# Six second-half score products summed on VectorE, their collects in one batch behind the first output tiles, one own value sum

**Profiler page.** One profiled execution on the slowest core, in us unless ns is written; L12 is line 12 of the kernel. 1 busy time (PEld: TensorE's weight loads), 2 busy tenths in 40 slices (PEclk: granted clock), 3 DMA queues, 4 the chain that ended last, 5 costly groups with the idle time before them and its releaser, 6 DMA issues.

```text
span 84.1 us, 1572 instructions; the slowest of 8 cores (83.1 to 84.1 us)
## 1 busy us (share of the span) xinstructions
PE 79.3 (94%) x570; PEld 70.9 (84%) x570; DVE 62.6 (74%) x97; ACT 43.3 (51%) x106; POOL 57.1 (68%) x64
## 2 busy tenths in 40 slices
PE   4999879999999999999999999999999999999970
PEld 4776769999999998899999998897787888888860
DVE  2054514865695799795999899787999999986780
ACT  6243299448669353299526767624340075648000
POOL 0000079999999979946989999999880389890000
PEclk9999999999999999999999999999999999999999
DMA  0969999899978987549995400000000899000085
GB/s 8 254 171 239 290 299 330 192 222 226 226 253 274 355 288 225 186 57 207 318 242 214 125 0 0 0 0 0 12 0 0 107 207 182 2 0 0 17 304 178
DMA packets 7447, 13.07 MB, mean 155 GB/s; under 512 B 912, under 2 KB 1296, under 8 KB 7440
## 3 DMA queue, kind: packets, MB, share of 16 engines
q1 hardware_dynamic: 6912, 11.93, 49.7%
q0 software_dynamic: 528, 1.05, 7.4%
HBM read 11.93 MB, written 1.05 MB: 154 GB/s over the span
## 4 chain that ended last, share of the span: by engine, by line
PE 81%; DMA 9%; SPq 2%; POOL 2%; DVE 1%; issue 1%; ACT 1%
PE ps_q L351 26%; PE ps_k L351 25%; DMA raw<-in_wk 9%; PE ps_o L412 4%; PE ps_k L447 4%; PE ps_k L451 4%; PE ps_k L448 4%; PE ps_o L447 2%; PE ps_q L448 2%; PE ps_q L447 2%; PE ps_o L451 2%; PE ps_o L448 2%; PE ps_q L451 2%; POOL wk_lo L801 2%; PE ps_s L423 1%; SPq L312 1%
## 5 line engine op out<-in xcount | busy, mean ns | idle before, releaser
L801 POOL TENSOR_TENSOR wk_lo<-raw,wk_hi 128x512 fp32r<-128x512 f32 x7 | 9.1, 1305 | 10.6 <-ACT wk_hi L516 10.6
L671 DVE SCALAR_TENSOR_TENSOR value_terms_apart<-keys,key_to_value,ps_s 128x768 f32<-128x768 f32 x12 | 12.0, 1006 | 0.1
L351 PE MATMUL ps_k<-x_hi,wk_hi 128*128 128x258 f32 (+1 forms) x64 | 10.8, 288 | 0.7 <-ACT x_hi L523 0.4
L651 DVE SCALAR_TENSOR_TENSOR score_terms_apart<-ps_q,biases,keys 128x768 f32<-128x768 f32 x8 | 8.1, 1015 | 3.8 <-PE ps_q L351 3.0
L351 PE MATMUL ps_k<-x_hi,wk_lo 128*128 128x258 f32 (+1 forms) x64 | 10.6, 285 | 0.3 <-DVE wk_lo L622 0.2
L351 PE MATMUL ps_q<-x_hi,wq_hi 128*128 128x256 f32 x64 | 10.7, 286 | 0.0
L351 PE MATMUL ps_k<-x_lo,wk_hi 128*128 128x258 f32 (+1 forms) x64 | 10.6, 284 | 0.0
L351 PE MATMUL ps_q<-x_hi,wq_lo 128*128 128x256 f32 x64 | 10.5, 284 | 0.0
L540 ACT ACTIVATE keys<-ps_k,neg_cond_key 128x257 f32<-128x257 f32 (+1 forms) x16 | 7.6, 475 | 5.5 <-PE ps_k L351 5.5
L351 PE MATMUL ps_q<-x_lo,wq_hi 128*128 128x256 f32 x64 | 10.4, 281 | 0.0
L801 POOL TENSOR_TENSOR wo_lo<-raw,wo_hi 128x512 fp32r<-128x512 f32 x8 | 10.3, 1297 | 0.1
(11 more groups left out here) (106 smaller groups left out, 168.2 us busy)
## 6 DMA issues: line engine op xcount, KB each, us to landing
raw<-in_wk SPq DMA_DIRECT2D x8, 256.0 KB, 5.9
raw<-in_wq SPq DMA_DIRECT2D x8, 256.0 KB, 5.8
raw<-in_wv SPq DMA_DIRECT2D x8, 256.0 KB, 6.7
raw<-in_wo SPq DMA_DIRECT2D x8, 256.0 KB, 4.5
x_raw<-in_xT SPq DMA_DIRECT2D x4, 264.0 KB, 5.7
raw<-in_x SPq DMA_DIRECT2D x4, 256.0 KB, 3.7
raw<-in_bo POOLq DMA_DIRECT2D x1, 1024.0 KB, 10.3
out<-raw SPq DMA_DIRECT2D x3, 256.0 KB, 2.2
```

What stands on the lines that cost most here:

```text
L351: mm = pe.matmul(dst, stat[a](k), mov[b](k), start=(a, b, k) == (0, 0, 0), stop=(a, b, k) == last)
L651: dve.scalar_tensor_tensor(dst, each_tap(ps_q[n % 2][:, 0:HALF]), bq[:, c:c + 1], window(c, h), ALU.add, ALU.mult).then_inc(score_term_rea ...
L671: dve.scalar_tensor_tensor(dst, window(c, h).rearrange("p j (b n) -> p b n j", b=2), key_to_value[:, c:c + 1], alpha, ALU.add, ALU.mult).t ...
L801: pool.tensor_tensor(w_lo[w][:, c, :], raw_slot(item), w_hi[w][:, c, :].bitcast(F32), ALU.subtract).then_inc(w_low_pool, 1)
```

**Starting point.**

| | before |
|---|---|
| time, median of 3 runs | 85.86 us (85.26 to 85.89) |
| profiled execution, its time | 85.92 us |
| its span on the slowest core | 84.1 us (the cores: 83.1 to 84.1 us) |
| granted TensorE clock | 0.999 to 1.000 on every core |
| PE busy | 79.3 us (94%), 570 matmuls |
| DVE busy | 62.6 us (74%), 97 instructions |
| ACT busy | 43.3 us (51%) |
| POOL busy | 57.1 us (68%) |

**Task.**

```python
# x: (4, 1024, 512), ax: (4, 512); 16 heads of 64 channels; three taps around each token and one condition row
q = (x @ WQ_w + WQ_b).reshape(Bx, Lx, nh, d)
k = (x @ WK_w + WK_b).reshape(Bx, Lx, nh, d)
ak = (ax @ WK_w + WK_b).reshape(Bx, 1, nh, d)
av = (ax @ WV_w + WV_b).reshape(Bx, 1, nh, d)
pad_k = jnp.pad(k, ((0, 0), (1, 1), (0, 0), (0, 0)))
k_shift = jnp.stack([pad_k[:, t:Lx + t] for t in range(3)], axis=3)
K = jnp.concatenate([akb, k_shift], axis=3)      # akb, avb: ak, av for every token
V = jnp.concatenate([avb, k_shift], axis=3)
scores = jnp.einsum('blhd,blhjd->blhj', q, K) / jnp.sqrt(jnp.float32(d))
alphas = jax.nn.softmax(scores, axis=-1)
att = jnp.einsum('blhj,blhjd->blhd', alphas, V).reshape(Bx, Lx, nh * d)
return x + att @ WO_w + WO_b
```

**Change tried.** VectorE sums six of the second half's score products instead of three; the collects of the second half (three instead of six) stand in one batch behind the fourth output matmul group, instead of two batches. The order of the first half's output groups changes: two more of the second tile stand ahead of the second spread, and none between the second half's. Since the sum takes both banks of `ps_o01` for longer, the PSUM copies of the first half's high parts move to `ps_k[1]` (five of them), and the keys from chunk 2 of the second half on all use `ps_k[0]`. Of the second half's value sums VectorE makes one (chunk 7) instead of two (0 and 7), GpSimd seven instead of six. Only the last chunk of the last tile is split over two banks.

```diff
@@ -83,25 +83,25 @@
 
 LAST_COLS = (slice(0, C // 2), slice(C // 2, C))
 
-LAST_CS = (NC - 2, NC - 1)
+LAST_CS = (NC - 1,)
 
 
 SUMMED = 7
 FIRST_COLLECTS = 1 + NC - SUMMED
 
-SECOND_SUMMED = 3
+SECOND_SUMMED = 6
 SECOND_COLLECTS = 1 + NC - SECOND_SUMMED
-SECOND_SLOTS = (0, 1, 2, 3, 1, 2, 0, 3)
+SECOND_SLOTS = (0, 1, 2, 1, 2, 1, 2, 3)
 
 
 POOL_COND = [4, 5, 6, 7]
 DVE_COND = [c for c in range(NC) if c not in POOL_COND]
 
 
-DVE_SUMS = [(1, 0), (1, NC - 1)]
-
-
-FIRST_COPIES = [(0, c) for c in range(4)]
+DVE_SUMS = [(1, NC - 1)]
+
+
+FIRST_COPIES = [(0, c) for c in range(5)]
 LATER_COPIES = [(0, 5)] + [(1, c) for c in range(NC)]
 COPIES = FIRST_COPIES + LATER_COPIES
 
@@ -188,7 +188,7 @@
         high_alpha = [ps_o0[h][:, (TAPS + 2) * GT:(2 * TAPS + 2) * GT].rearrange("p (j n) -> p j n", j=TAPS)
                       for h in range(2)]
         cond_row = ps_o0[1]
-        high_copy = {hc: (ps_o0[0] if hc in FIRST_COPIES else ps_q[1][:])[:, 0:HALF] for hc in COPIES}
+        high_copy = {hc: (ps_k if hc in FIRST_COPIES else ps_q)[1][:, 0:HALF] for hc in COPIES}
 
         alpha = ps_s[:].rearrange("p (b n) -> p b n", b=2)[:, :, 0:TAPS * P].rearrange("p b (n j) -> p b n j", j=TAPS)
 
@@ -268,6 +268,10 @@
 
             return (SUMMED, SECOND_SUMMED)[h]
 
+        def key_bank(n):
+
+            return ps_k[n % 2 if n < NC + 2 else 0]
+
         def score_slot(h, c):
 
             return score_term[SECOND_SLOTS[c] if h else c % S_SLOTS]
@@ -376,9 +380,9 @@
                 if (h, c) == (1, 0):
                     before.append(((0, 1, 0), second_x_low_ready, 1))
                 if n >= 2:
-                    pe.wait_ge(k_ready, n - 1)
+                    pe.wait_ge(k_ready, n - 1 if n < NC + 3 else n)
                 cols = slice(0, XCOLS) if h == 0 else slice(1, HALF + 1)
-                dst = ps_k[n % 2][:, 0:XCOLS if h == 0 else HALF]
+                dst = key_bank(n)[:, 0:XCOLS if h == 0 else HALF]
                 mm, ended = three_passes(dst, weights("k", c), tokens(h, cols), before, ks, **order)
                 if ended:
                     mm.then_inc(k_done, 1)
@@ -441,7 +445,7 @@
                     pe.wait_ge(w_hi_ready, SPLIT.index(("o", c)) + 1)
                     pe.wait_ge(*low_done(("o", c)))
                     if c == 0:
-                        pe.wait_ge(att_ready, len(FIRST_COPIES))
+                        pe.wait_ge(score_sum_ready, SUMMED - 1 + SECOND_SUMMED - 1)
                 dst = ps_o[2 * h + t][:]
                 hi, lo = (part[h][:, c, t * P:(t + 1) * P] for part in (att_hi, att_lo))
                 pe.matmul(dst, hi, w_hi["o"][:, c, :], start=c == 0, stop=False)
@@ -474,33 +478,29 @@
                 if c == 0:
                     for cc in range(SUMMED - 1, NC):
                         collect_scores(0, cc)
-                if c == 6:
-                    for cc in range(SECOND_SUMMED - 1, 5):
-                        collect_scores(1, cc)
                 if c == 2:
                     spread_weights(0)
                 queries_of(1, c)
 
             for c in range(NC - 2):
                 output_of(0, c, 0)
-                if c == 0:
-                    for cc in range(5, NC):
+                if c == 3:
+                    for cc in range(SECOND_SUMMED - 1, NC):
                         collect_scores(1, cc)
             pe.wait_ge(score_term_ready, 2 * NC)
-            output_of(0, 0, 1)
+            for c in range(3):
+                output_of(0, c, 1)
             spread_weights(1)
+            for c in range(3, NC - 2):
+                output_of(0, c, 1)
             for c in range(NC - 2, NC):
                 output_of(0, c, 0)
-            for c in range(1, NC - 2):
                 output_of(0, c, 1)
 
             pe.wait_ge(k_ready, 2 * NC)
-            fill = {1: NC - 2, 3: NC - 1}
-            for c in range(NC - 2):
+            for c in range(NC - 1):
                 output_of(1, c, 0)
                 output_of(1, c, 1)
-                if c in fill:
-                    output_of(0, fill[c], 1)
 
             for c in LAST_CS:
                 output_of(1, c, 0)
@@ -536,7 +536,7 @@
                     act.wait_ge(neg_cond_ready, c + 1)
                     src, dst = ps_k[n % 2][:, 1:XCOLS], keys[:, c, 1:XCOLS]
                 else:
-                    src, dst = ps_k[n % 2][:, 0:HALF], keys[:, c, XCOLS:XCOLS + HALF]
+                    src, dst = key_bank(n)[:, 0:HALF], keys[:, c, XCOLS:XCOLS + HALF]
                 act.activation(dst, src, ACT.Identity, bias=neg_cond_key[:, c:c + 1]).then_inc(k_ready, 1)
 
             def cond_sum(c):
@@ -557,7 +557,7 @@
                 if (h, c) in COPIES:
                     n = COPIES.index((h, c))
                     if n == 0:
-                        act.wait_ge(score_sum_ready, SUMMED - 1 + SECOND_SUMMED - 1)
+                        act.wait_ge(k_ready, NC + 2)
                     else:
                         act.wait_ge(att_ready, SEQ[COPIES[n - 1]] + 1)
                     if (h, c) == LATER_COPIES[0]:
@@ -642,8 +642,9 @@
                     dve.wait_ge(group_alpha_ready, 1)
                 if h == 1:
 
-                    dve.wait_ge(scores_collected, FIRST_COLLECTS + max(c - (NC - 3), 0))
-                    dve.wait_ge(score_sum_ready, SUMMED - 1 + (SECOND_SUMMED - 1 if c > SECOND_SUMMED else 0))
+                    dve.wait_ge(scores_collected, FIRST_COLLECTS)
+
+                    dve.wait_ge(score_sum_ready, SUMMED - 1 + (0, 0, 0, 1, 2, 3, 4, 4)[c])
                 dve.wait_ge(q_done, n + 1)
                 dve.wait_ge(k_ready, n + 1)
                 if n == 0:
@@ -760,12 +761,15 @@
             sum_scores(1, 2)
             value_terms(0, 1)
             score_terms(1, 3)
+            sum_scores(1, 3)
             value_low(0, 0)
             value_terms(0, 2)
             value_low(0, 1)
             value_terms(0, 3)
             for c in range(4, 7):
                 score_terms(1, c)
+                if c < SECOND_SUMMED:
+                    sum_scores(1, c)
                 value_terms(0, c)
                 value_low(0, c - 2)
             score_terms(1, 7)
@@ -775,16 +779,13 @@
             softmax_weights(1)
             value_low(0, 6)
             value_low(0, 7)
-            value_terms(1, 0)
-            value_terms(1, 1)
-            own_value(1, 0)
-            value_terms(1, 2)
-            for c in range(3, NC):
-                value_low(1, c - 3)
+            for c in range(4):
                 value_terms(1, c)
-            value_low(1, NC - 3)
+            for c in range(4, NC):
+                value_low(1, c - 4)
+                value_terms(1, c)
             own_value(1, NC - 1)
-            for c in range(NC - 2, NC):
+            for c in range(NC - 4, NC):
                 value_low(1, c)
             for t in range(TILES - 1):
                 add_residual(t).then_inc(out_ready, 1)
```

**Outcome.** New time over old: 1.0109, so slower.

| | before | after |
|---|---|---|
| time, median | 85.81 us (8 runs) | 86.68 us (8 runs) |
| ratio to before, 95% interval | | 1.0109 (1.0076 to 1.0141) |
| granted TensorE clock, cores of the profiled execution | 0.999 to 1.000 | 0.992 to 1.000 |
| profiled execution, its time and span | 85.92, 84.1 us | 86.79, 85.0 us |
| PE busy, matmuls | 79.3 us (94%), 570 | 78.3 us (92%), 543 |

The kernel is 1.1% slower, about 0.9 us. TensorE does less, VectorE and GpSimd more. Some executions run in a slower state (92 to 94 us here); the medians are taken over all executions, the ratios over the others alone. TensorE's clock is no part of the difference: on the profiled core it is 1.00 after the change in the stretches from 44 to 60 and from 60 to 84 us, as before.

The account below looks back on a forecast made before the run. TensorE was taken as nearly saturated (94% busy), but the tail passes to VectorE: 1.2 us later value sums less 0.5 us spare gives 0.7 us, taken as 0.5 us because medians wander: 86.35 us, range 85.5 to 87.1.

Parts of the forecast that it names:

- One batch of collects less: Ahead of the last query tile, TensorE saves one 1.22 us score-collect batch and a shorter query tile, together 1.4 us.
- More than half of it lost around the second softmax: Spread matmuls and value products start about 0.8 us late, taking more than half of TensorE's 1.4 us.
- Three more sums: Ahead of the last score product, VectorE pays 2.8 us; idle time absorbs nearly 2, so second softmax starts 0.9 us later.
- The spread and the value products 0.8 us late: Behind the second softmax, TensorE's spread matmuls and value products start at 65.1 us instead of 64.3.
- GpSimd's seven sums done near 77.1 us: In the second half's value stage, seven sums of about 1.55 us from about 66.2 us end 1.2 us later.
- The end passes from TensorE to VectorE: The kernel's tail, which followed TensorE, now follows VectorE and ends 1.2 - 0.5 = 0.7 us later.
- TensorE itself ends its tiles about 0.5 us earlier: At the kernel's end, TensorE finishes about 0.5 us earlier, which no longer helps because the tail follows VectorE.
- the split over one chunk: Splitting the last tile over one head chunk only takes back 0.35 us of TensorE's earlier end.
- The tail 0.7 us later: At the kernel's end, 1.2 us later value sums less VectorE's 0.51 us to spare; 0.5 us taken for the forecast.
- The sum of the rows: The profile rows gave an end 0.7 us later; the forecast took 0.5 us, as medians wander by 0.3 us.
- the likeliest class: The whole kernel's time within 1% of before, given a chance of 0.60.
- The other side: VectorE keeps up, the end follows TensorE, 1.4 us less 0.35 us for the tail: 84.9 us; faster by over 1%: 0.13.

**Why the prediction was right in direction and only about half the size.**

The main cause of the 1.1% (0.9 us) is VectorE. The three added sums stand ahead of the second half's last score product, so the second softmax starts 0.97 us later, and everything behind it, value products (0.94 us later), GpSimd's sums and VectorE's last additions (0.88), follows. Shown by leaving two of the three out, with the collects placed two groups earlier: the value products came 0.92 us earlier, VectorE's last addition 0.93, and the kernel came down 1.2%, to 0.9986 of before; with the old tail (the last tile split over two chunks) and VectorE's two own value sums on top, to 0.9939, against 1.0049 with all sums in. That fastest kernel keeps the new PSUM places and the new order of the first half's output groups, so neither of them makes the kernel slower than before. The second cause, about 0.4 us by the traces, is the seventh value sum on GpSimd: giving it back to VectorE, in the places of before, took off 0.53%. With the own value sum of chunk 7 only moved one low part later, TensorE's wait went too but the last low part stayed where it was, and the time fell by no more than 0.17%.

Point by point, what was predicted:

- One batch of collects less takes 1.4 us off TensorE: right, 1.45 us measured (first output tile at 56.07 instead of 57.52 us). More than half of it lost around the second softmax: right too, 0.95 us, in waits for the last score product, a low part and the softmax's weights.
- Three more sums cost VectorE 2.8 us, of which idle time takes up nearly 2, so that the softmax starts 0.9 us later: measured 0.97 us. Each sum costs 0.99 us rather than 0.93, because it needs the product just ahead of it: a product that a sum follows holds VectorE for 1.04 us instead of 0.93, and the sum itself for 0.88 (50.15, 51.19, 52.07 us). The Trainium skill, "VectorE: DVE Perf Modes", on the TRN2 errata, has (N+151)/0.96 ns for an fp32 addition of two tensors, measured at 512 and 2048 elements; the estimate from it for 768 elements is 957 ns. The trace agrees with 0.96 to 0.97 us, although one input lies in PSUM.
- The spread and the value products 0.8 us late, GpSimd's seven sums done near 77.1 us: the spread matmuls start at 64.58 instead of 63.67 us (0.91), the value products at 65.28 instead of 64.34 (0.94), and the seven sums end at 77.26 us.
- The end passes from TensorE to VectorE: right. The old tail, which lets TensorE finish the third tile a group earlier, left VectorE adding without a pause and moved the time by 0.16%, within the uncertainty.
- **The step that failed: "TensorE itself ends its tiles about 0.5 us earlier, which no longer helps".** It ended 0.28 us later, and its last pass for the third tile came 1.00 us later (80.65 instead of 79.65 us), so VectorE, which should have run on without a pause, still waited 0.17 us for it. One term was left out: the own value sum of the last chunk was also moved ahead of the low part of chunk 4, which then started at 75.87 us, and TensorE's group for that chunk took 1.36 us instead of 0.69. Another was too small: the split over one chunk was priced at 0.35 us, but it finishes the third tile one group nearer to TensorE's end (0.82 us ahead of the last matmul instead of 1.54, so 0.72). Either of the two undone alone gave 0.2 to 0.3 us in the trace.
- The tail 0.7 us later, cut to 0.5 us because medians wander: the last addition came 0.88 us later and the time 0.9 us. The last low part was 1.34 us late rather than 1.2; VectorE's pause took up 0.34 us of that, not 0.51, and the last additions, which ran closer together, 0.11. The sum of the rows should have stood; uncertainty belongs in the range, not in the middle. With 86.35 us the forecast was 0.3 us under the 86.68 us measured, inside its range of 85.5 to 87.1, and the likeliest class, within 1%, just missed at 1.09%.
- The other side, 84.9 us if VectorE kept up, 0.96 us below before: it didn't keep up here. With two sums left out, the old tail and both own value sums back, the kernel took 85.09 us beside 85.48 of before, 0.5 us less (0.61%), about half of that figure, and the end was VectorE's even then. That 85.09 lies near 84.9 is because before, too, was faster beside those runs.

The Trainium skill, "Perfetto Trace Analysis", under identifying the most-contended engine, says to optimize the engine with the highest occupancy first, and to judge TensorE by MFU or by its weight loads rather than its matmuls. Over the whole span TensorE leads either way: 94% in matmuls and 84% in weight loads, VectorE 74%. Its way to the first output tile was cut by 1.45 us and the kernel got slower. The same page's remark, under its optimization strategy, that the most-contended engine can change over time fits these traces better. From 44 to 60 us before (the stretch, its us, then busy us of PE, PEld, DVE, ACT and POOL, clock, DMA share, GB/s):

```profile
44.00:60.00 16.00, 16.00 (x156) 14.29 (x156) 14.46 (x19) 9.03 (x19) 15.29 (x19) 1.00 0.14 45
```

and after:

```profile
44.00:60.00 16.00, 15.97 (x135) 14.64 (x138) 15.90 (x21) 9.29 (x20) 14.83 (x18) 1.00 0.17 50
```

VectorE, at 90% (14.46 us), stood level with TensorE's weight loads (14.29) in this stretch, and the change brought it to 99% (15.90).

**What to carry to other kernels.**

Moving work off a saturated engine pays only as far as the engine that takes it has idle time ahead of the next point where the two meet: here three operations of 1 us met 2 us of idle time, and the third went straight to the end. With one of the three in, the value products started where they had before; a still earlier softmax would have gained nothing, as VectorE then waited 0.76 us for TensorE's spread matmuls. Work out the idle time of the taker up to that point, in its own stage, and price an operation by the start-to-start distance with its dependence, not by its duration alone. Then check each reordering that rides along for the one result that now comes later, because small waits of 0.15 to 0.7 us ate all that the saturated engine had won.

**What the runs showed of the hardware that was not expected.**

Where VectorE's last additions ran without a pause, the last stores took longer. The chain's last addition ended 0.71 us earlier than before with two sums left out and the rest put back, but the time fell by 0.52 us only (0.61%); with the old tail and both own value sums put back and all sums in it ended 0.22 us later and the time rose by 0.42 us. The stores of the last tile's two column halves (128 KB each, the last number is the us from issue to landing), before:

```profile
out<-raw SPq DMA_DIRECT2D x2, 128.0 KB, 1.8
```

and with two sums left out, the old tail and both own value sums put back:

```profile
out<-raw SPq DMA_DIRECT2D x2, 128.0 KB, 2.4
```

Before, the first two tiles' stores had left ahead of a pause of VectorE; here all five follow each other while the queues move 325 to 403 GB/s. The span ended 2.1 us behind the last addition before and 2.6 us here. In the other kernels without a pause of VectorE these two stores took 2.1 to 2.3 us, in the two with one 1.9 us (the change) and 2.1 us (two sums left out alone). That the crowding makes the difference is inferred from this, and was not tried by itself. What also was not tried by itself is the earlier place of the collects, which moved together with the two sums. The changed kernel's trace leaves little for the place alone: there the collects already wait for the last score product (59.87 us), and VectorE works without a gap up to the softmax at 60.71 us, so collects placed earlier could not have brought it forward.
